# Layer 0's experts run on gathered rows of their own tokens instead of on all tokens

### What is the reference?

```python
def _L0_ffn_ref(x, router_w, gate_w, up_w, down_w):
    B, T, D, F, E, K = (2, 128, 256, 96, 16, 2)
    scores = jnp.einsum('btd,de->bte', x, router_w).astype(jnp.float32)
    probs = jax.nn.softmax(scores, axis=-1)
    routing_weights, routing_idx = jax.lax.top_k(probs, K)
    routing_weights = routing_weights / jnp.sum(routing_weights, axis=-1, keepdims=True)
    one_hot = jax.nn.one_hot(routing_idx, E, dtype=x.dtype)
    combine = jnp.einsum('btk,btke->bte', routing_weights, one_hot)
    g = jnp.einsum('btd,edf->ebtf', x, gate_w)
    u = jnp.einsum('btd,edf->ebtf', x, up_w)
    h = jax.nn.silu(g) * u
    expert_out = jnp.einsum('ebtf,efd->ebtd', h, down_w)
    return jnp.einsum('ebtd,bte->btd', expert_out, combine)

def reference(...):
    ...
    x = x + ga * _L0_attn_ref(h, ...)
    h = _layernorm(x, axis=-1) * (1 + cb) + sb
    x = x + gb * _L0_ffn_ref(h, L0_ffn_router_w, L0_ffn_gate_w, L0_ffn_up_w, L0_ffn_down_w)
    ...
```

### Which lines change?

The router scores are computed on their own in float32. VectorE picks each token's two experts, TensorE ranks the tokens of each expert with triangular products, and a plan puts the 4,096 pairs of token and expert into 48 tiles of 128 slots, each of which belongs to one expert. The normed rows are written to memory and gathered from there tile by tile through indirect DMA; TensorE loads each tile's expert number into a register and addresses the weights with it. The results are stored, and in retention each token gathers its two result rows, the second added to the first in the DMA, and adds them to its x. The weights of retention are now scaled by GpSimd in the expert block and cut into high and low parts at the start of retention. The memory of the expert weights is laid out by expert, with the down weights padded to 128 rows. The core of the diff, without the removed lines of `gated_mlp`:

```diff
+        keep.add("raw_late", [B * J * (D + 16)])
...
+        keep["r2"] = keep["raw_late"][:, 0:B * J * D].rearrange("p (j b d) -> p b j d", j=J, b=B)
+        keep.add("found", [2, B * J], U32)
+        expert_rows = nc.dram_tensor("expert_rows", (SLOTS * P, D), F32, kind="Internal").ap()
...
-            signals = {}
+                    mix_and_key_value(nc, early_sem, a, bank, keep, lay0, Memory(nc, tmp, "mix_"), norm)
+            rows_in = [sem(f"rows_in{i}") for i in range(3)]
             with ExitStack() as tmp:
-                gated_mlp(nc, sem, a, bank, keep, Memory(nc, tmp, "experts_"), ("experts",), lay0, None, signals)
+                attention_and_routing(nc, sem, bank, keep, lay0, Memory(nc, tmp, "route_"), rows_in, past)
+            with ExitStack() as tmp:
+                expert_tiles(nc, sem, a, bank, keep, lay0, Memory(nc, tmp, "expert_"), rows_in, expert_rows)
+        keep.pair("late", [max(qkvg + w_o, ffn + ffn_down)])
...
-                    sp.dma_start(m["raw"][i][:], a[name][bass.ds(t, 1)].rearrange("a p k n -> p (a k) n")).then_inc(raw_in[i], 16)
+                    if i < 2:
+                        sp.dma_start(m["raw"][i][:], a[name][bass.ds(t, 1)].rearrange("a p k n -> p (a k) n")).then_inc(raw_in[i], 16)
+                        continue
+                    for e, to, c, of, n in segments:
+                        sp.dma_start(m["raw"][i][to:to + n, e, :].rearrange("p (j d) -> p j d", j=J // 2),
+                                     a[name][:, of:of + n, bass.ds(t * (EG * FE // P) + c, 1), :].rearrange("j p c d -> p (j c) d")
+                                     ).then_inc(raw_in[i], 16)
...
+            for x in lay0["w_dn"]:
+                nc.gpsimd.memset(f32(x[FE:P, :, :]), 0.0).then_inc(padded, 1)
+            pool.wait_ge(padded, 2)
...
+def attention_and_routing(nc, sem, bank, keep, lay0, m, rows_in, past):
...
+            for t in range(J):
+                sp.wait_ge(h_ready.sem, h_ready.now(t, B - 1))
+                sp.dma_start(lay0["h_rows"][B * t * P:B * (t + 1) * P, :].rearrange("(b p) d -> p b d", p=P), m["h"][t % 3][:]).then_inc(rows_in[t % 3], 16)
...
+            def add_attention(t):
+                v.wait_ge(attn.sem, attn.now(t))
+                x = keep["x"][:, :, t, :]
+                nc.vector.tensor_tensor(x, x, ATT(t)[:].rearrange("p (b d) -> p b d", b=B), ALU.add).then_inc(added.sem, 1)
+            def norm(t):
+                v.wait_ge(added.sem, added.now(t))
+                mv, rs, diff = m["mv"][t % 2], m["rstd"][t % 2], m["diff"][t % 2]
+                moments(nc, v, step, keep["spare"], [(m["stats"][b][:], mv[:, b, :], row(keep["x"], b, t)) for b in range(B)], moment)
+                v.wait_ge(moment.sem, moment.now(t, B - 1))
+                for b in range(B):
+                    last = nc.vector.scalar_tensor_tensor(diff[:, b, :], row(keep["x"], b, t), mv[:, b, 0:1], lay0["ffn_shift_scale"][:, b, 1, :],
+                                                          ALU.subtract, ALU.mult)
+                step(last)
+                v.wait_ge(rstd.sem, rstd.now(t))
+                if t > 2:
+                    v.wait_ge(rows_in[t % 3], 16 * (t // 3))
+                    v.wait_ge(hT.sem, hT.now(t - 3))
+                for b in range(B):
+                    nc.vector.scalar_tensor_tensor(m["h"][t % 3][:, b, :], diff[:, b, :], rs[:, b:b + 1], lay0["ffn_shift_scale"][:, b, 0, :],
+                                                   ALU.mult, ALU.add).then_inc(h_ready.sem, 1)
+            def choose(g):
+                here = slice(GROUP * g, GROUP * g + GROUP)
+                logit, rest, same, code = (m[n][:, g] for n in ("logit", "rest", "same", "code"))
+                v.wait_ge(logits.sem, logits.now(2 * g + 1))
+                nc.vector.tensor_copy(logit, LOGIT(g)[:, 0:GROUP * E].rearrange("p (n e) -> p n e", n=GROUP)).then_inc(read.sem, 1)
+                v.wait_ge(read.sem, read.now(g))
+                for k, (values, top, code_of) in enumerate(((logit, m["top"], m["best"]), (rest, m["next"], m["second"]))):
+                    hot = m["hot"][:, k, here, :]
+                    step(nc.vector.tensor_reduce(top[:, g], values, AX.X, ALU.max))
+                    step(nc.vector.tensor_tensor(same, values, over_experts(top[:, g]), ALU.is_equal))
+                    step(nc.vector.tensor_tensor(code, same, over_tiles(m["below"][:]), ALU.mult))
+                    step(nc.vector.tensor_reduce(code_of[:, g], code, AX.X, ALU.min))
+                    step(nc.vector.tensor_tensor(hot, over_tiles(m["below"][:]), over_experts(code_of[:, g]), ALU.is_equal))
+                    if k == 0:
+                        step(nc.vector.scalar_tensor_tensor(rest, hot, LOWEST, logit, ALU.mult, ALU.add))
+                nc.vector.tensor_tensor(m["member"][:, here, :], m["hot"][:, 0, here, :], m["hot"][:, 1, here, :], ALU.add).then_inc(members.sem, 1)
+                nc.vector.tensor_tensor(m["lead"][:, g], m["top"][:, g], m["next"][:, g], ALU.subtract).then_inc(lead.sem, 1)
+                v.wait_ge(members.sem, members.now(g))
+                step(nc.vector.tensor_reduce(m["inside"][:, g], f32(m["member"][:, here, :]).rearrange("p n e -> p e n"), AX.X, ALU.add))
+                step(nc.vector.tensor_tensor(m["before"][:, g + 1], f32(m["before"][:, g]), m["inside"][:, g], ALU.add))
+            def positions(g):
+                here = slice(GROUP * g, GROUP * g + GROUP)
+                v.wait_ge(ranked.sem, ranked.now(g))
+                if g == 0:
+                    v.wait_ge(listed, 2)
+                rank, full, cell = (m[n][:, :, here] for n in ("rank", "full", "cell"))
+                nc.vector.tensor_tensor(m["chosen"][:, g], m["hot"][:, :, here, :],
+                                        RANK(g)[:, 0:GROUP * E].rearrange("p (n e) -> p n e", n=GROUP).unsqueeze(1).to_broadcast([P, 2, GROUP, E]),
+                                        ALU.mult).then_inc(rank_read.sem, 1)
+                v.wait_ge(rank_read.sem, rank_read.now(g))
+                step(nc.vector.tensor_reduce(rank, m["chosen"][:, g], AX.X, ALU.add))
+                step(nc.vector.tensor_tensor(m["passed"][:, g, :, :, 1:E], rank.unsqueeze(3).to_broadcast([P, 2, GROUP, E - 1]),
+                                             m["edge"][:, 1:E].unsqueeze(1).unsqueeze(1).to_broadcast([P, 2, GROUP, E - 1]), ALU.is_ge))
+                step(nc.vector.tensor_reduce(full, m["passed"][:, g, :, :, 1:E], AX.X, ALU.add))
+                step(nc.vector.scalar_tensor_tensor(cell, full, -float(P), rank, ALU.mult, ALU.add))
+                for n in range(GROUP * g, GROUP * g + GROUP):
+                    for k in range(2):
+                        last = nc.vector.tensor_scalar(spot[:, k, n, :], m["line"][:], m["cell"][:, k, n:n + 1], None, ALU.is_equal)
+                last.then_inc(spots.sem, 1)
...
+            def plan():
+                v.wait_ge(counted, 1)
+                step(nc.vector.tensor_tensor(m["over"][:], RANK(NG)[:, 0:E].unsqueeze(2).to_broadcast([P, E, E]),
+                                             m["edge"][:].unsqueeze(1).to_broadcast([P, E, E]), ALU.is_gt))
+                step(nc.vector.tensor_reduce(m["tiles"][:], m["over"][:], AX.X, ALU.add))
...
+                for c in range(4):
+                    k, here = chunk(c)
+                    if c > 1:
+                        v.wait_ge(weights.sem, weights.now(c - 2))
+                        v.wait_ge(sorted_rows.sem, sorted_rows.now(c - 2))
+                    nc.vector.tensor_tensor(m["same_slot"][c % 2][:], m["line"][:, 0:SLOTS].unsqueeze(1).to_broadcast([P, TILES // 2, SLOTS]),
+                                            m["slot"][:, k, here].unsqueeze(2).to_broadcast([P, TILES // 2, SLOTS]), ALU.is_equal).then_inc(same.sem, 1)
+                    v.wait_ge(same.sem, same.now(c))
+                    nc.vector.tensor_tensor(m["sorting"][c % 2][:, :, 0, :], m["same_slot"][c % 2][:],
+                                            m["token"][:, here].unsqueeze(2).to_broadcast([P, TILES // 2, SLOTS]), ALU.mult).then_inc(tokens.sem, 1)
...
+                nc.vector.tensor_scalar(lay0["slot_row"][:], RANK(NG + 1)[:, 0:SLOTS], 0.25, None, ALU.add)
+                nc.vector.tensor_copy(lay0["slot_weight"][:], RANK(NG + 1)[:, SLOTS:2 * SLOTS])
+                v.wait_ge(turned, 1)
+                nc.vector.tensor_copy(lay0["plan"][0:1, :], RANK(NG)[0:1, P:P + SLOTS])
+            for t in range(J):
+                add_attention(t)
+                norm(t)
+                if t > 1:
+                    choose(t // 2 - 1) if t % 2 == 0 else positions(t // 2 - 1)
+            choose(NG - 1)
+            positions(NG - 1)
+            plan()
...
+            for c in range(4):
+                k, here = chunk(c)
+                pe.wait_ge(tokens.sem, tokens.now(c))
+                pe.wait_ge(weights.sem, weights.now(c))
+                for n in range(TILES // 2):
```

(220 more changed lines are left out.)

762 lines of the change are left out of this document (329 added, 433 removed).

### What did one profiled run look like?

One profiled execution on the slowest core, in us unless ns is written; L12 is line 12 of the kernel. 1 busy time (PEld: TensorE's weight loads), 2 busy tenths in 40 slices (PEclk: granted clock), 3 DMA queues, 4 the chain that ended last, 5 costly groups with the idle time before them and its releaser, 6 DMA issues. The chain is left out here.

```text
span 872.8 us, 14342 instructions
## 1 busy us (share of the span) xinstructions
PE 766.7 (88%) x4812; PEld 684.9 (78%) x4812; DVE 627.7 (72%) x1607; ACT 328.1 (38%) x762; POOL 265.7 (30%) x383
## 2 busy tenths in 40 slices
PE   5777786999999999995799999998886999999997
PEld 1566675999999999984678887887785888888886
DVE  2665655687778778766799788977743798888765
ACT  2443422323333433322254335434413444443442
POOL 0266632232232232124456455645511000000000
PEclk9567656999999999996799889988957999999998
DMA  8111100000000000004011011001003010000001
GB/s 276 55 54 54 54 12 1 14 12 0 12 12 0 12 12 12 0 1 102 10 32 30 2 32 32 24 9 33 0 1 81 26 25 9 1 2 25 1 25 48
DMA packets 29856, 24.99 MB, mean 29 GB/s; under 512 B 18432, under 2 KB 26752, under 8 KB 29568
## 3 DMA queue, kind: packets, MB, share of 16 engines
q1 hardware_dynamic: 28352, 23.87, 9.3%
q10 hardware_dynamic: 1472, 0.71, 0.4%
HBM read 22.48 MB, written 2.10 MB: 28 GB/s over the span
## 5 line engine op out<-in xcount | busy, mean ns | idle before, releaser
L920 POOL TENSOR_TENSOR experts_hid<-experts_prod,experts_share 128x384 f32<-128x384 f32 x64 | 53.7, 840 | 181.2 <-DVE experts_prod L997 181.2
L1108 ACT ACTIVATE experts_th<-bank 128x384 f32<-128x384 f32 x64 | 31.5, 492 | 75.5 <-PE bank L103 75.2
L103 PE MATMUL bank<-w_down_hi,experts_h_hi 128*128 128x256 f32 x192 | 55.5, 289 | 1.7 <-DVE experts_tmp L948 1.2
L1361 DVE SCALAR_TENSOR_TENSOR mlp_silu<-mlp_th,bank 128x512 f32<-128x512 f32 (+1 forms) x48 | 32.9, 686 | 32.3 <-ACT mlp_th L1432 31.8
L103 PE MATMUL bank<-w_down_lo,experts_h_hi 128*128 128x256 f32 x192 | 54.1, 282 | 0.0
L103 PE MATMUL bank<-w_down_hi,experts_h_lo 128*128 128x256 f32 x192 | 54.1, 282 | 0.0
L1439 ACT CAST mlp_h_hi<-mlp_prod 128x512 fp32r<-128x512 f32 (+1 forms) x48 | 29.9, 623 | 63.0 <-DVE mlp_prod L1364 61.7
L995 DVE SCALAR_TENSOR_TENSOR experts_silu<-experts_th,bank 128x384 f32<-128x384 f32 x64 | 35.3, 551 | 22.5 <-ACT experts_th L1108 20.8
L103 PE MATMUL bank<-w_gate_hi,experts_f_hi 128*128 128x384 f32 (+1 forms) x128 | 49.1, 383 | 2.1 <-DVE experts_f_lo L973 1.3
L1432 ACT ACTIVATE mlp_th<-bank 128x512 f32<-128x512 f32 (+1 forms) x48 | 28.7, 597 | 51.2 <-PE bank L103 50.3
L1119 ACT CAST experts_h_hi<-bank 128x384 fp32r<-128x384 f32 x64 | 30.2, 490 | 43.1 <-PE bank L1177 43.1
(11 more groups left out here) (295 smaller groups left out, 2733.4 us busy)
## 6 DMA issues: line engine op xcount, KB each, us to landing
ret_rope<-in_rope SPq DMA_DIRECT2D x8, 512.0 KB, 3.6
setup_wmod<-in_wmod SPq DMA_DIRECT2D x2, 1536.0 KB, 9.3
x<-in_x SPq DMA_DIRECT2D x1, 2048.0 KB, 19.8
out<-x SPq DMA_DIRECT2D x8, 256.0 KB, 2.3
mix_raw_w_gate<-in_w_gate SPq DMA_DIRECT2D x4, 384.0 KB, 3.1
mix_raw_w_up<-in_w_up SPq DMA_DIRECT2D x4, 384.0 KB, 3.7
mix_raw_w_down<-in_w_down SPq DMA_DIRECT2D x4, 384.0 KB, 3.7
experts_cut_raw<-in_w_qkvg SPq DMA_DIRECT2D x8, 192.0 KB, 2.4
```

The lines of the kernel that those rows point to most:

```text
L103: done = nc.tensor.matmul(out, lhs[x], rhs[y], start=(first and i == 0 and k == 0), stop=(last and i == n - 1 and k == 2), skip_group_chec ...
L920: nc.gpsimd.tensor_tensor(m["hid"][s][:].rearrange("p (e f) -> p e f", f=FE), m["prod"][s][:].rearrange("p (e f) -> p e f", f=FE), m["shar ...
L1108: nc.scalar.activation(m["th"][s][:], gate_of(s, gr), ACT.Tanh, scale=0.5).then_inc(th.sem, 1)
L1361: nc.vector.scalar_tensor_tensor(m["silu"][k % 2][0:r, :], m["th"][k % 2][0:r, :], 1.0, GATE(k)[0:r, :], ALU.add, ALU.mult).then_inc(silu. ...
```

### What were the times without the change?

| what | before |
|---|---|
| median of 3 runs | 876.36 us |
| the profiled execution's own time | 874.48 us |
| span of its profile | 872.8 us |
| PE (TensorE matmul) busy | 766.7 us, 88% of the span, 4812 instructions |
| DVE (VectorE) busy | 627.7 us, 72% |
| ACT (ScalarE) busy | 328.1 us, 38% |
| POOL (GpSimd) busy | 265.7 us, 30% |
| DMA packets, of them under 512 B | 29856, 18432 |

### What was predicted before the run?

Chains were to replace TensorE as the bound of the experts' stage: 91 + 113 + 14 + 16 + 7 + 5 = 246 us against 266, so 856; with some chains overlapping, 845 us was predicted, range 795 to 895.

### Faster or slower?

Change in run time: +2.3%.

The changed kernel took 894.58 us (median of 4 runs, 888.92 to 900.01), the kernel before beside it 876.38 us. The ratio is 1.0229 with a 95% interval from 1.0152 to 1.0306, so the change costs about 20 us by the ratio (13 to 27 by its interval; the medians lie 18.2 us apart). The profiled execution took 897.33 us, with a span of 895.6 us.

What follows compares the result with a forecast made beforehand.

Steps and rivals of the forecast that it cites:

- Dense expert products, the bound of the old stage: Layer 0's experts: TensorE, busy 235 of 244 us, bounds the old stage; 48 tiles replace 256 tile-expert products.
- Routing, scan and plan: 91 us: Ahead of the expert tiles: routing chains 64 us, scan and set-up 7, plan and sorting matmuls 20.
- A pair of tiles every 4.7 us, 127 us with both ends: Expert tiles: 24 pairs, each a 4.7 us loop from gate-up to gate-up, 113 us, plus 14 at both ends.
- The way to a slower kernel that was named: Expert tiles: register loads or GpSimd's gathers set 7 us a pair, adding 55 us, about 900; slower overall had 0.26.
- Retention's start: 16 us more: Before retention's first norm: eight weight pieces cut and fourteen gathers add about 16 us to the 28 us start.
- About 7 us more in all: Retention's loop: GpSimd gets a product and a sum per turn, 1.3 us each, and gathers; about 7 us more.
- 5 us for padding and the scattered down weights: First stage (mix and key/value): padding and a scattered w_down load cost 5 us.

### Why was the prediction wrong?

The forecast was 845 us (795 to 895) with 0.70 for faster. The time was 894.6 us, at the upper edge of that range, against 876.4 before, so the direction was wrong. The main cause: retention gives back 75 us, of which 69 (26 at its start and 43 in its loop of turns) are the gathers and sums that add the expert results to x. GpSimd issues all the gathers and does six of the eight sums, in program order ahead of instructions that the other engines wait for. With them left out the kernel took 829.0 us. With the same work moved behind the causal masks of each turn, which GpSimd applies to the scores, it took 864.6 us against 896.9 us for the changed kernel beside it, and was 1.1% faster than the kernel before (873.9 us). So the place of the work decides 33 of the loop's 43 us; at the start no run separated the place from the amount.

- *Dense expert products, the bound of the old stage, all but go.* Right. Experts and routing took 202.6 us instead of 264.2, and TensorE was busy for 136 us of them instead of 247.
- *Routing, scan and plan: 91 us.* Right: 90.0 us. The parts came out too: 8 us for scan and set-up, 61 for the steps by tile and 21 for the plan, where 7, 64 and 20 were counted.
- *A pair of tiles every 4.7 us, 127 us with both ends.* The loop was the right one, the size too high: 4.0 us a pair and 112.6 us in all. TensorE's clock, which was counted as below full, stood at 0.92 there; that this made the difference is likely but not shown. Gathers and register loads (0.30 us each) were hidden, as counted. The way to a slower kernel that was named, their setting a pace of 7 us a pair, did not come about; the time it gave, 900 us, was nearly met for another reason, which is luck.
- *Retention's start: 16 us more, for cutting eight weight pieces and for fourteen gathers.* Mis-sized: 35.1. With gathers and sums left out 25.9 of them went; the cutting and the rest are the other 9.2. Fourteen gathers at 1.0 to 1.6 us each, 0.3 us between them and a wait of 2.9 us for the first to land stand ahead of the first rsqrt of the norm, which came 24.3 us after GpSimd's first gather. For 16.5 of these the first tile's own rows were under way, and for 7.9 the rsqrt stood behind gathers of later tiles. Four more gathers, a product and a sum (8.7 us) then stand ahead of the first mask.
- *"About 7 us more in all" in retention's loop.* This is the step that failed: 40.3 us. The prediction read that GpSimd was busy 115 of 220 us and let its idle time absorb most of the new work, a product and a sum of 1.3 us each per turn and the gathers, which it did not price. That idle time lay in the middle of a turn (6.7 us behind the masks), while the new work was put at the end, where GpSimd had 2.5 us to spare ahead of the mask. A turn's 9.2 us thus came out as a mask that followed the last rsqrt after 9.9 us instead of 3.4. Beside GpSimd's product and sum two passes of VectorE took 1.91 us instead of 0.77 as well, which made a copy late that TensorE waits for. Over the loop TensorE waited 22.0 us for the masked scores instead of 6.1 and 13.3 us for that copy instead of 5.8, and it ran longer at half its clock: the granted clock of the loop fell from 0.87 to 0.78. Extra matmuls in the waits brought the clock of a 41.4 us turn from 0.70 to 0.91 and took 4.2 us off it.
- *5 us for padding and the scattered down weights.* Mis-sized: 9.0. Two memsets on GpSimd (3.51 and 3.66 us) stand ahead of the first low parts, and TensorE's wait for those grew from 3.4 to 8.3 us, which is 4.9 of the 9.0.

By the terms: 90.0 + 112.6 + 35.1 + 40.3 + 9.0 = 287 us for 264, where the prediction had 246 for 266.

With the work behind the masks, a VectorE pass with two SBUF operands took 1.97 us beside GpSimd's product, alone 1.22, and the product took 2.30 instead of 1.28. The Trainium skill, page "SBUF — State Buffer", section "Who interferes with whom", says that such an instruction contends with a GpSimd instruction that reads SBUF, and that the one that comes second is blocked; these rows agree.

In a turn of the changed kernel TensorE started 256-column matmuls 0.12 us apart before a wait of 1.98 us and 0.21 us apart behind it. The Trainium skill, page "TensorE: Matmul & The Clock Gate", section "HAM oscillation — how this bites in real kernels", describes a loop in which each turn's wait for data costs the full clock again; the turns at 0.70 here, and at 0.91 with extra matmuls in the waits, agree with it. In the kernel before the clock fell in a turn too, from 1.00 to 0.50, behind waits of at most 0.84 us, but was back some 7 us later instead of 20.

### What carries over to other kernels?

An engine's idle share does not say where new work fits: look up in the timeline between which instructions the idle time lies, and what the next instruction of that engine's program releases. Here the same work cost 33 us less of a 278 us loop when it stood behind the instruction that others wait for instead of ahead of it. Look also at what runs beside the new work: product and sum slowed passes of VectorE at either place. When a stage is made sparse, price the way back too: collecting the results per token cost 69 us where the sparse products had saved 62.

### What did the runs show of the hardware that was not expected?

- An indirect DMA of 128 rows of 1 KB occupied GpSimd for 0.95 us, and 1.64 us where it added to its destination; 0.3 us lay between two, and a tile gather landed 2.7 to 5.7 us after its issue (median 3.6).
- A wait of only 1.98 us was followed by TensorE's lower clock, and 38 idle-filling matmuls per turn made the kernel 12 us faster (884.94 against 896.92 us) though they compute nothing. About half of that came in the last turn of retention, which fell from 32.2 to 25.9 us.
- Two VectorE passes that scale 128x256 elements took 1.91 us beside a GpSimd product and sum, and 0.77 us without them.
- A matmul whose weights are addressed through a register, loaded from SBUF by TensorE's queue in 0.30 us, kept the usual spacing of 0.11 us within a pair of expert tiles.
